# The first sequence's normalised x is transposed on TensorE and normalised by GpSimd, with other load and statistics order

### Which function is being tuned?

```python
xn = layernorm(x)                       # over the last axis, eps 1e-5
q, k, v = (split_heads(xn @ W) for W in (Wq, Wk, Wv))          # 16 heads of 128
scores = einsum('bhsd,bhtd->bhst', q, k) * 128**-0.5 + mask    # blocks of 64, |bi - bj| <= 2
s = merge_heads(softmax(scores) @ v) @ Wo
g = ((silu(xn @ gate_w.T * gate_s) * (xn @ up_w.T * up_s)) @ down_w.T) * down_s
out = x + s * silu(g)                   # gate and up 5632 wide
```

### Which lines change?

For the first sequence (tiles 0 to 15) the normalised tile no longer goes through HBM. GpSimd normalises it (the second sequence's tiles too), TensorE transposes it in sixteen 128x128 blocks into the two banks of `ps`, and VectorE copies each bank of eight blocks into the chunk's buffer. The statistics, mean/variance and rstd tiles are doubled, and VectorE takes the statistics of tile t+2 before it moves tile t. The load order alternates the first weight pieces with tiles 4 to 7, and the scale vectors are loaded later. SyncE stores the four transposed chunks as they are to a new HBM tensor, and the first two feed-forward windows load them from there with plain loads. The second sequence keeps its stores and transposing loads; its rstd and stores move by some attention steps.

```diff
--- before.py
+++ after.py
@@ -95,8 +95,9 @@
 
 
     o = [("x", t) for t in range(4)]
-    o += [("r", r_qk(0, 0)), ("r", r_qk(0, 1)), ("v", 0, 0), ("v", 0, 1), ("r", r_qk(0, 2)), ("r", r_qk(0, 3))]
-    o += [("x", t) for t in range(4, 16)]
+    o += [("r", r_qk(0, 0)), ("x", 4), ("v", 0, 0), ("v", 0, 1), ("x", 5), ("r", r_qk(0, 1)),
+          ("x", 6), ("r", r_qk(0, 2)), ("x", 7), ("r", r_qk(0, 3))]
+    o += [("x", t) for t in range(8, 16)]
     for q in range(1, 16):
         o += [("v", q, 0), ("v", q, 1)]
         for i in range(4):
...
@@ -130,7 +131,8 @@
     ds = dram("ds", [128, 16], F32, "ExternalInput")
     ident = dram("ident", [128, 128], BF16, "ExternalInput")
     out = dram("out", [16, 8, 128, 512], F32, "ExternalOutput")
-    xn_h = dram("xn_h", [8, 512, DM], BF16, "Internal")
+    xn_h = dram("xn_h", [4, 512, DM], BF16, "Internal")
+    xt_h = dram("xt_h", [4, 128, 8192], BF16, "Internal")
     ao_h = dram("ao_h", [8, 128, NH, 512], BF16, "Internal")
 
     with ExitStack() as es:
...
@@ -140,10 +142,10 @@
         stage = ec(nc.sbuf_tensor("stage", [128, NST, 2048], F32))
         ident_sb = ec(nc.sbuf_tensor("ident_sb", [128, 128], BF16))
         eps_t = ec(nc.sbuf_tensor("eps_t", [128, 1], F32))
-        bn6 = ec(nc.sbuf_tensor("bn6", [128, 24], F32))
-        mv = ec(nc.sbuf_tensor("mv", [128, 2], F32))
-        lnv = ec(nc.sbuf_tensor("lnv", [128, 1], F32))
-        rstd = ec(nc.sbuf_tensor("rstd", [128, 1], F32))
+        bn6 = [ec(nc.sbuf_tensor(f"bn6_{i}", [128, 24], F32)) for i in range(2)]
+        mv = [ec(nc.sbuf_tensor(f"mv{i}", [128, 2], F32)) for i in range(2)]
+        lnv = [ec(nc.sbuf_tensor(f"lnv{i}", [128, 1], F32)) for i in range(2)]
+        rstd = [ec(nc.sbuf_tensor(f"rstd{i}", [128, 1], F32)) for i in range(2)]
         mx = ec(nc.sbuf_tensor("mx", [128, 2], F32))
         nms = ec(nc.sbuf_tensor("nms", [128, 2], F32))
         sums = ec(nc.sbuf_tensor("sums", [128, 2], F32))
...
@@ -168,6 +171,9 @@
         ln_done = semaphore("ln_done")
         rs_done = semaphore("rs_done")
         xn_done = semaphore("xn_done")
+        x_mm = semaphore("x_mm")
+        x_ev = semaphore("x_ev")
+        xt_st = [semaphore(f"xt_st{i}") for i in range(4)]
         xn_st = [semaphore(f"xn_st{i}") for i in range(4)]
         xn_in = [semaphore(f"xn_in{i}") for i in range(5)]
         u_a = semaphore("u_a")
...
@@ -221,11 +227,6 @@
                 e.wait_ge((u_a, u_b)[k - 2], u_dn(w, hb, 1) + 1)
 
         def sync_program(sp):
-            sp.dma_start(out=ident_sb[:], in_=ident).then_inc(c_in, 16)
-            sp.dma_start(out=gs_sb[:], in_=gs).then_inc(c_in, 16)
-            sp.dma_start(out=us_sb[:], in_=us).then_inc(c_in, 16)
-            sp.dma_start(out=ds_sb[:], in_=ds).then_inc(c_in, 16)
-
             def load_piece(n, item):
                 slot = n % NST
                 if n >= NST:
...
@@ -254,21 +255,31 @@
                         src = dw[(k - 88) // 4][:, c0:c0 + cols]
                 sp.dma_start(out=stage[:, slot, 0:cols], in_=src).then_inc(st_in[slot], 16)
 
+            def store_chunk(c):
+
+                sp.wait_ge(x_ev, 8 * (c + 1))
+                sp.dma_start(out=xt_h[c], in_=bf(XN[c], 8192)).then_inc(xt_st[c], 16)
+
             def transpose_chunk(cg):
                 for k in range(4):
-                    sp.wait_ge(xn_st[k], 16 * (cg + 1))
+                    sp.wait_ge(xn_st[k], 16 * (cg - 3))
                 if cg >= 5:
 
                     sp.wait_ge(u_b, 128)
+                    sp.wait_ge(xt_st[cg - 5], 16)
                 sp.dma_start(out=bf(XN[cg % 5], 8192).rearrange("p (c t) -> p c t", t=512),
-                             in_=xn_h[cg], transpose=True).then_inc(xn_in[cg % 5], 16)
+                             in_=xn_h[cg - 4], transpose=True).then_inc(xn_in[cg % 5], 16)
 
             def load_xnw(w):
 
                 sp.wait_ge(u_b, u_dn(w - 1, 0, 0) if w else N_QKV)
                 for tc in range(2):
-                    sp.dma_start(out=bf(XNW[tc], 8192).rearrange("p (c t) -> p c t", t=512),
-                                 in_=xn_h[2 * w + tc], transpose=True).then_inc(xnw_in[tc], 16)
+                    if w < 2:
+                        sp.wait_ge(xt_st[2 * w + tc], 16)
+                        sp.dma_start(out=bf(XNW[tc], 8192), in_=xt_h[2 * w + tc]).then_inc(xnw_in[tc], 16)
+                    else:
+                        sp.dma_start(out=bf(XNW[tc], 8192).rearrange("p (c t) -> p c t", t=512),
+                                     in_=xn_h[2 * w + tc - 4], transpose=True).then_inc(xnw_in[tc], 16)
 
             def load_aow(w):
                 if w:
...
@@ -292,10 +303,15 @@
 
             for n, item in enumerate(LOADS):
                 load_piece(n, item)
-                if item in (("x", 7), ("x", 11), ("x", 15)):
-                    transpose_chunk(item[1] // 4 - 1)
-                if item == ("v", 1, 1):
-                    transpose_chunk(3)
+                if item == ("x", 0):
+                    sp.dma_start(out=ident_sb[:], in_=ident).then_inc(id_in, 16)
+                if item == ("r", r_qk(0, 3)):
+                    sp.dma_start(out=gs_sb[:], in_=gs).then_inc(c_in, 16)
+                    sp.dma_start(out=us_sb[:], in_=us).then_inc(c_in, 16)
+                    sp.dma_start(out=ds_sb[:], in_=ds).then_inc(c_in, 16)
+                for c in range(4):
+                    if item == ("r", r_qk(1 + c // 2, 1 + 2 * (c % 2))):
+                        store_chunk(c)
                 if item == ("r", r_qk(8, 0)):
                     transpose_chunk(4)
                 if item == ("r", r_qk(9, 0)):
...
@@ -319,8 +335,23 @@
                 sp.wait_ge(o_st[k], 16 * len(range(k, 128, 3)))
 
         def pool_program(gp):
+            def normalise_x(n, t):
+                gp.wait_ge(rs_done, t + 1)
+                if 2 <= t < 16 or t >= 18:
+                    if t < 16:
+
+                        gp.wait_ge(x_mm, 2 * (t - 1))
+                    else:
+
+                        gp.wait_ge(xn_st[(t - 2) % 4], 16 * ((t - 18) // 4 + 1))
+                elif t >= 16:
+                    gp.wait_ge(x_mm, 32)
+                gp.tensor_scalar(bf(LNX[t % 2], 2048), stage[:, n % NST, :], mv[t % 2][:, 0:1], rstd[t % 2][:, 0:1],
+                                 op0=ALU.subtract, op1=ALU.mult).then_inc(xn_done, 1)
+
             for n, item in enumerate(LOADS):
                 if item[0] == "x":
+                    normalise_x(n, item[1])
                     continue
                 slot = n % NST
                 gp.wait_ge(st_in[slot], 16 * (n // NST + 1))
...
@@ -346,7 +377,10 @@
                 if tc == 0:
                     wait_cast(te, ("r", r_qk(q, i)))
                 if q % 8 == 0 and i == 0:
-                    te.wait_ge(xn_in[cg % 5], 16 * (cg // 5 + 1))
+                    if seq == 0:
+                        te.wait_ge(x_ev, 8 * (tc + 1))
+                    else:
+                        te.wait_ge(xn_in[cg % 5], 16)
                 if u >= 2:
                     te.wait_ge(ev_a, u - 1)
                 wsl = ring[:, r_qk(q, i) % R, :]
...
@@ -456,10 +490,24 @@
                                    bf(AOW[tc] + 512 * dc, 512), start=(dc == 0), stop=(dc == 15))
                 mm.then_inc(u_b, 1)
 
-            te.wait_ge(c_in, 64)
+            def transpose_x(t):
+                te.wait_ge(xn_done, t + 1)
+                for half in range(2):
+                    if t:
+                        te.wait_ge(x_ev, 2 * t - 1 + half)
+                    for k in range(8):
+                        mm = te.transpose(ps[:, half, :].bitcast(BF16)[:, 128 * k:128 * (k + 1)],
+                                          bf(LNX[t % 2] + 1024 * half + 128 * k, 128), ident_sb[:])
+                    mm.then_inc(x_mm, 1)
+
+            te.wait_ge(id_in, 16)
+            for t in range(4):
+                transpose_x(t)
             for u in range(16):
                 qk_group(u)
                 v_group(u)
+                if u < 12:
+                    transpose_x(u + 4)
             for a in range(N_ATT):
                 scores(a)
                 if a < N_QKV - 16:
...
@@ -480,29 +528,28 @@
 
         def vector_program(ve):
             ve.memset(eps_t[:], 1e-5).then_inc(c_set, 1)
-            ve.wait_ge(c_in, 64)
-
-            def ln_stats(t, half):
+
+            def ln_stats(t, quarters):
                 n = POS[("x", t)]
                 slot = n % NST
                 ve.wait_ge(st_in[slot], 16 * (n // NST + 1))
-                for c in (2 * half, 2 * half + 1):
-                    i = ve.bn_stats(bn6[:, 6 * c:6 * (c + 1)], stage[:, slot, 512 * c:512 * (c + 1)])
-                i.then_inc(bn_done, 1)
-                if half:
-                    ve.wait_ge(bn_done, 2 * (t + 1))
-                    if t:
-                        ve.wait_ge(xn_done, t)
-                    ve.bn_aggr(mv[:], bn6[:]).then_inc(mv_done, 1)
-
-            def ln_apply(t):
```

(74 more changed lines are left out.)

### Where does the old version spend its time?

How to read it: one execution, slowest core, us unless ns; L and a number is a source line. 1 busy time by engine, 2 the same in 40 slices (tenths; PEclk the granted TensorE clock), 3 DMA queues, 4 the chain that set the end, 5 groups by cost and what they waited for, 6 DMA issues and landing times.

```text
span 5921.8 us, 80797 instructions; the slowest of 8 cores (5902.8 to 5921.8 us)
## 1 busy us (share of the span) xinstructions
PE 5705.3 (96%) x30592; PEld 2872.7 (49%) x30592; DVE 1449.5 (24%) x3073; ACT 886.6 (15%) x2082; POOL 1305.3 (22%) x708
## 2 busy tenths in 40 slices
PE   3899999999977999999999999999999999999999
PEld 1566666666643444444444444444444444444444
DVE  4366655555552111111111111111111111111111
ACT  1233333333321010000001000000100000010000
POOL 0111111111101222222222222222222222222222
PEclk9999999999988999999999999999999999999999
DMA  9533324122123444665544466554446555444554
GB/s 243 139 128 131 136 83 125 69 67 82 61 75 119 156 153 148 174 211 199 195 157 154 148 188 212 187 192 157 155 148 205 189 197 188 156 156 148 175 201 146
DMA packets 290363, 911.30 MB, mean 154 GB/s; under 512 B 149696, under 2 KB 149696, under 8 KB 202944
## 3 DMA queue, kind: packets, MB, share of 16 engines
q1 hardware_dynamic: 257728, 839.00, 44.2%
q10 hardware_dynamic: 32256, 67.12, 3.0%
HBM read 805.39 MB, written 67.11 MB: 147 GB/s over the span
## 4 chain that ended last, share of the span: by engine, by line
PE 88%; DVE 5%; issue 3%; ACT 2%; DMA 1%; SPq 1%; DVEq 0%; ACTq 0%; POOL 0%; POOLq 0%
PE pu L427 41%; PE pu L442 21%; PE pu L354 10%; PE pu L455 7%; PE pu L366 5%; PE pt L391 2%; ACT arena L628 2%; DVE mx L514 1%; PE pav L406 1%; PE ps L380 1%; DVE nms L518 1%; DVE arena L528 1%; SPq L263 1%; DMA stage<-x 1%; DMA arena<-xn_h 0%
## 5 line engine op out<-in xcount | busy, mean ns | idle before, releaser
L427 PE MATMUL pu<-arena,ring 128*128 128x512 bf16 x11264 | 2434.5, 379 | 0.0
L338 POOL CAST ring<-stage 128x2048 bf16<-128x2048 f32 (+1 forms) x672 | 1245.8, 1854 | 4162.2 <-PE pu L427 1835.4
L427 PEld LDWEIGHTS pu<-arena,ring 128*128 128x128 bf16 x11264 | 1102.8, 98 | 1330.8 <-issue 3.5
L442 PE MATMUL pu<-arena,ring 128*128 128x512 bf16 x5632 | 1236.5, 379 | 0.0
L354 PE MATMUL pu<-arena,ring 128*128 128x512 bf16 x4096 | 931.7, 381 | 115.7 <-DMA arena<-xn_h 115.7
L442 PEld LDWEIGHTS pu<-arena,ring 128*128 128x128 bf16 x5632 | 551.1, 98 | 664.5
L571 DVE SCALAR_TENSOR_TENSOR arena<-pu,us_sb,arena 128x512 bf16<-128x512 f32 x352 | 264.3, 751 | 2164.9 <-PE pu L427 2164.9
L354 PEld LDWEIGHTS pu<-arena,ring 128*128 128x128 bf16 x4096 | 402.0, 98 | 571.7 <-issue 124.0
L672 ACT ACTIVATE arena<-pu,gs_sb 128x512 f32<-128x512 f32 x352 | 241.9, 687 | 2181.8 <-PE pu L427 2181.8
L366 PE MATMUL pu<-arena 128*128 128x256 bf16 x4096 | 489.0, 273 | 0.0
L455 PE MATMUL pu<-arena,ring 128*128 128x512 bf16 x2048 | 462.9, 379 | 0.0
(11 more groups left out here) (24 smaller groups left out, 1212.4 us busy)
## 6 DMA issues: line engine op xcount, KB each, us to landing
stage<-gu SPq DMA_DIRECT2D x352, 1024.0 KB, 4.9
stage<-dw SPq DMA_DIRECT2D x128, 1024.0 KB, 6.4
stage<-wqk SPq DMA_DIRECT2D x64, 1024.0 KB, 7.5
stage<-wo SPq DMA_DIRECT2D x64, 1024.0 KB, 7.5
stage<-dw SPq DMA_DIRECT2D x64, 768.0 KB, 6.0
stage<-x SPq DMA_DIRECT2D x32, 1024.0 KB, 8.9
stage<-wv SPq DMA_DIRECT2D x32, 1024.0 KB, 5.7
arena<-xtr SPq DMA_DIRECT2D x128, 256.0 KB, 7.9
```

The source lines that it names most:

```text
L338: gp.tensor_copy(ring[:, r % R, 0:cols], stage[:, slot, 0:cols]).then_inc(wcast, 1)
L427: mm = te.matmul(pu[2 * (u % 2) + which][:], wsl[:, 128 * hc:128 * (hc + 1)], bf(XNW[tc] + 512 * hc, 512), start=(hc == 0), stop=(hc == 15))
L442: mm = te.matmul(pu[2 * (u % 2)][:], ring[:, r_dn(w, hb, ic // 16) % R, 128 * (ic % 16):128 * (ic % 16 + 1)], bf(hdn(ic) + 512 * tc, 512), ...
```

### How fast was the old version?

| | before |
|---|---|
| time, median of 3 runs | 6247.71 us |
| lowest, highest run | 5908.67, 6484.52 us |
| profiled execution: time | 5923.35 us |
| profiled execution: span of the slowest core | 5921.8 us (8 cores: 5902.8 to 5921.8 us) |
| granted TensorE clock, mean of each core | 0.989 to 0.990 |
| TensorE matmul busy | 5705.3 us, 96% |
| VectorE, ScalarE, GpSimd busy | 24%, 15%, 22% |
| HBM read, written | 805.39 MB, 67.11 MB |
| a load of x (1024 KB), issue to landing, median | 8.9 us |
| a load of Q/K weights (1024 KB), issue to landing, median | 7.5 us |

### Faster or slower?

Run time went up by 2.1%.

The changed kernel is slower: 6029.86 and 6041.73 us against 5908.67 and 5912.22 us before, a ratio of 1.0212 with a 95% interval of 1.0167 to 1.0257. That is slower beyond the noise; whether it is by more than 2% stays open. The forecast of 5870 us, range 5845 to 5898, missed in direction. (In some executions the cores of one die or of both show a lower granted clock, whatever the kernel, and those cores are left out of the comparisons.)

What follows compares the result with a forecast made beforehand. The prediction took TensorE's waits for data to bound the prologue and TensorE's throughput the feed-forward part. Some 42 us off the prologue, nothing elsewhere, gave 5870 us against 5909 to 5923 before, range 5845 to 5898.

Steps and rivals of the forecast that it cites:

- The prologue: Time before the first attention step: first sequence's projections done at about 160 us instead of about 202, saving some 42 us.
- the long waits for the transposing loads: In the first 250 us, Q/K matmuls wait 115.7 us for transposing loads of xn; the change removes these loads.
- a round of 13 to 14 us for three tiles: Prologue: tiles arrive three at a time; landing, statistics, rstd and GpSimd normalisation take about 13 to 14 us a round.
- The chain of statistics running two tiles ahead: Prologue: VectorE takes tile t+2's statistics before moving tile t, so the first Q/K group waits for tile 5, about 54 us.
- Nothing else pays: After the prologue no gain: TensorE is busy 391.5 of 400 us from 600 to 1000 us, and throughout the feed-forward part.
- several attention steps of slack on GpSimd: Attention: the second sequence's tiles, normalised on GpSimd, have several attention steps of slack.
- The way to the other side: GpSimd's two-operand pass, far slower than its cast, holds weight casts in both sequences: about 5960 us; slower had chance 0.02.

### Why was the prediction wrong?

The main cause of the slowdown: the second sequence's 16 layer-norm tiles, normalised by GpSimd in one instruction of 7.24 us each in the middle of attention. While such a pass runs, VectorE's scaling of the row maxima, 0.17 us alone, does not finish; it took 6.01 us and ended with the pass. TensorE stood idle for 5.25 us and then ran at a granted clock of 0.50 (1.2 GHz), so that the next Q/K group took 4.96 us instead of 3.62. On the profiled core it is 35.1 us from one GpSimd normalisation to the next, (827.5 - 300.7) / 15, where the kernel before takes 25.5 us from one VectorE normalisation to the next, (709.4 - 326.6) / 15. That is 9.6 us for each of 16 tiles, about 150 us, as much as the attention part of that core grew (1620.8 to 1770.6 us). On six of the eight cores it took 1737.8 to 1748.7 us, against 1613.7 to 1621.3 before, and the pace is 7.4 to 8.2 us a tile slower. The kernel before with this part of the change alone took 6037.63 us against 5910.79 to 5914.03. The changed kernel with the passes cut into four instructions took 5923.60 to 5928.07 us, with these tiles back on VectorE 5920.57 to 5924.42 us.

The Trainium skill, page "SBUF — State Buffer", section "Who interferes with whom", says that VectorE and GpSimd share a pair of SBUF ports, which a GpSimd instruction or a VectorE instruction in a two-port mode holds for its whole length while the other is fully blocked, and that copy, cast and tensor_scalar can enter such modes while `tensor_reduce` never contends. For the uncut pass the traces agree: all 128 scalings (tensor_scalar between SBUF tiles) that began beside one ended with it, and the reduction that began beside the same pass took its usual 0.96 us. For the pass cut into instructions of 512 columns (2.07 us each) they do not: the 216 scalings that began beside one took 0.17 us each, so there the other engine was not blocked for the whole instruction, and the measurement decides. That the port pair is the mechanism is the page's account; the runs show the hold and its length, not the port.

Point by point:

- **The prologue.** It was said that the long waits for the transposing loads (115.7 us of TensorE's first 250) go away and that the first scores move from about 202 to about 160 us, 42 us saved. Right in mechanism, and too large: they moved from 205.2 to 174.1 us on the profiled cores, 31 us, and by 26 us in the mean of the eight. The mis-sized term is the GpSimd normalisation, which was counted into a round of 13 to 14 us for three tiles without a duration of its own. At 7.24 us it takes 115.7 us of the first 250, and three tiles need 21.7 us of GpSimd alone. With all tiles normalised by VectorE the first scores came at 147.0 to 155.8 us on the four cores whose granted clock was 1.00 from 100 to 300 us. The 160 forecast is near that, but for another kernel than the one forecast. The chain of statistics running two tiles ahead was right: the first Q/K group waited for the sixth tile and started at 61.2 us, forecast 54.
- **"Nothing else pays", the step that failed.** It was said that a lighter VectorE finds no idle time to remove in the second sequence's layer norm, and that its tiles have several attention steps of slack on GpSimd. Nothing was indeed gained there. But a stretch in which TensorE is busy 391.5 of 400 us has nothing to give and everything to lose, and the prediction asked only the first question. It treated the moved pass as work on an idle engine with several steps of slack, and never asked what the pass does to VectorE, whose short instructions are in every attention step's chain. Put at nothing, this cost about 125 us when it was the only change to the kernel before.
- **The way to the other side.** A GpSimd pass far slower than its cast was named, at 5960 us and a chance of 0.02, but through weight casts queued behind it. The slow pass was right (7.24 us against 1.89 us for a cast) and the path wrong. With four instructions for each pass GpSimd worked longer in total (8.3 against 7.24 us a tile) and the kernel was about 110 us faster, so late casts do not set this time; from 300 to 1000 us TensorE never waited for one.
- **A second loss, not seen.** The change also moved rstd by two attention steps, and the normalisation behind it. A staging slot is freed later, and the in-order load queue then brings tiles 20, 24 and 28 after VectorE asks for them. With the second sequence on VectorE and the normalisation two steps later than before, the statistics waited 29.5 us for x in three waits and attention took 1648.1 us. In the old order there was no such wait, attention took 1618.7 us, and the kernel 5890.75 to 5894.72 us. These 29 us are about what the prologue had gained.
- **The sum.** On the profiled cores 31 us went off the prologue and about 150 us came on in attention, together 119 us; the spans differ by 118.4 us (5921.8 to 6040.2). The two losses do not add up. The GpSimd passes alone, in the old order, lengthened attention by some 124 us on six of eight cores, and the whole change lengthened it by 118 to 134 us on six of its own. So the late slots added little while the passes were there, and their 29 us came out once the passes were gone. The profiled core's further 20 to 30 us go with its lower clock from 400 to 600 us, 0.81 against 0.89 to 0.91 on the six; why it was lower on two cores stays open.

### What carries over to other kernels?

Moving elementwise work from VectorE to an idle GpSimd is not free for VectorE: find the VectorE instructions that will run beside it, ask whether a chain hangs on them, and price each at up to the length of one GpSimd instruction; if the move must be, cut the GpSimd work into instructions of fewer columns (here four of 512 instead of one of 2048 took about 110 us off) and read in the trace which VectorE instructions are still held. Where TensorE is 98% busy, ask of each moved instruction not what it gains but which wait it can open, and count the lower clock after the wait too. When a consumer of a staging buffer moves later in its engine's order, follow the in-order load queue to the next load that needs that slot.

### What did the runs show of the hardware?

- GpSimd's subtract-and-multiply of 128x2048 from float32 to bfloat16 with per-partition operands took 7.24 us, every time; its plain cast of the same shape takes 1.89 us, and VectorE's same operation 1.34 us. In pieces of 512 columns it took 2.07 us each.
- An instruction of two columns, 0.17 us alone, took up to 6.5 us beside a GpSimd pass. It is recorded as one long busy instruction and not as a wait, so VectorE's busy share hides it. The plain casts do it on a small scale: in the kernel before, the same instruction's longest time is 1.85 us, one cast.
- How long the GpSimd instruction lasts does not decide it alone. A cast of 2048 columns, 1.89 us, held the two-column instruction; a subtract-and-multiply of 512 columns, 2.07 us, held none of the 216 that began beside it.
- The lower clock adds to each wait of TensorE: after the 5.25 us of idle time the granted clock was 0.50 from 308 to 314 us and back at 1.00 by 316. Per tile the kernel lost 9.6 us on the profiled core and 7.4 to 8.2 us on the six cores whose mean clock fell less.
